# Expert activations of three blocks in fp16 parts, and the row maxima of sixteen heads moved in one piece

### Which function is being tuned?

```python
# A
qkv = x @ qkv_w.T + qkv_b;  q, k = rope(q), rope(k)
x = layernorm(x + softmax(q @ k.T * HD ** -0.5) @ v @ proj_w.T + proj_b)
# B
q, k, v = split(layernorm(x, ln1_w) @ c_attn_w)
y = x + softmax(causal(q @ k.T / sqrt(HD))) @ v @ c_proj_w
# M
xf = layernorm(y, ln2_w)
rw, sel = top_k(softmax(xf @ router_w), 2);  rw = rw / rw.sum(-1)
h = gelu(einsum('nc,ecf->enf', xf, w1e))        # all 8 experts
y_all = einsum('enf,efc->nec', h, w2e)
out = layernorm(x + y + (y_all[sel] * rw).sum(1))
```

### What does the change do?

Three of the four "up" steps of a unit now give `hid` as a high and a low fp16 part: ScalarE applies Gelu twice to the same PSUM banks (into the f32 `hid_f` and into the fp16 high part), and VectorE (9 steps) or GpSimd (3 steps, the first of units 0 to 2) subtracts to get the low part. `w2` is scaled by 64 and split in the same way by the new step "W split 4" for 12 of its 16 blocks, the gates are divided by 64, and "down" makes each of those products as three fp16 ones; the fourth block stays one f32 product. The maxima of all sixteen heads go through one "mt" step and one DMA, save for A's unit 0 and B's unit 3, which keep two. The pack DMAs start as soon as the high parts are there, in another order, `tmp` has four buffers and not two, and ORDER is another list.

```diff
@@ -84,6 +85,12 @@
 A_STEPS = {(s, k) for s in "AB" for k in ("v", "mt", "exp", "pv", "ot")} | {("M", "logits"), ("M", "up")}
 P_STEPS = {("W", "busy")}
 BUSY_PRODUCTS = 6
+HALVED = {("A", 0), ("B", UNITS - 1)}
+
+SPLIT_UPS = 3
+NS = SPLIT_UPS * NF // UPS
+WHOLE = 3
+GATED = 4
 
 
...
@@ -147,6 +154,9 @@
     steps = order_of(ORDER)
     d_at, a_at, pt_at, first_bank, before = places(steps)
 
+    split_ups = [x for x in steps if x[1] == "up" and x[3] < SPLIT_UPS]
+    vector_lows = {x for x in split_ups if x[2] == UNITS - 1 or x[3] > 0}
+
     x_v = x.rearrange("(n t p) c -> n p t c", t=TILES, p=P)
     out_v = out.rearrange("(n t p) c -> n p t c", t=TILES, p=P)
...
@@ -169,7 +179,8 @@
         wb = sb("wb", [P, 2, 3, C], f16)
         w1s = sb("w1s", [P, 2, E * F], f16)
         rts = sb("rts", [P, 2, E], f16)
-        w2s = sb("w2s", [P, NF, C])
+        w2s = sb("w2s", [P, 2, NS, C], f16)
+        w2x = sb("w2x", [P, NF - NS, C])
         projs = {"A": sb("proj_as", [P, C]), "B": sb("proj_bs", [P, C])}
         bcol = sb("bcol", [P, 4])
         bv = sb("bv", [C, 1])
...
@@ -212,13 +223,16 @@
         ve = each("ve", [P, 2, TILES])
         rstd = each("rstd", [P, 2, TILES])
 
-        hid = each("hid", [P, NF, T], n=2)
-        tmp = each("tmp", [P, E, C], n=2)
+        hid = each("hid", [P, 2, NS, T], f16, n=2)
+        hid_x = each("hid_x", [P, UPS, T], n=2)
+        hid_f = each("hid_f", [P, UPS, T], n=WHOLE)
+        tmp = each("tmp", [P, E, C], n=GATED)
 
         rt_f = sb("rt_f", [P, E])
         early = pt[PT_SLOTS - 1][:, :, :].rearrange("p h n -> p (h n)").rearrange("p (g c) -> p g c", c=C)
         wa_f, wb_f = early[:, 0:5, :], early[:, 5:8, :]
-        w1_f = [x[:, :, :].rearrange("p e c -> p (e c)") for x in tmp]
+        w1_f = [x[:, :, :].rearrange("p a n -> p (a n)") for x in hid_f[0:2]]
+        w2_f = [x[:, :, :] for x in tmp[0:2]]
         lg = each("lg", [P, TILES, E])
         ahead = sb("ahead", [P, TILES * E, E])
         rank = each("rank", [P, TILES, E])
...
@@ -300,6 +318,24 @@
         def a_done(*step):
 
             return a_at[step] + 1
+
+        def low_made(*step):
+
+            mine = step in vector_lows
+            ups = [x for x in split_ups if (x in vector_lows) == mine]
+            return vector_low if mine else pool_low, ups.index(step) + 1
+
+        def joins(u, h):
+
+            return sum(2 if ("B", w) in HALVED else 1 for w in range(u)) + h + 1
+
+        def head_rows(s, u, q, pair):
+
+            if (s, u) in HALVED:
+                at = HALF * (q // 2) + J * pair + q % 2
+                return slice(at, at + 3, 2)
+            at = HALF * pair + q
+            return slice(at, at + J + 1, J)
 
         def max_chunk(c):
 
@@ -324,12 +360,14 @@
                     if s == "A":
                         sp.wait_ge(scaled[u], 2)
                         for w in range(2):
-                            sp.wait_ge(parted[w], u + 1)
+                            sp.wait_ge(highs[w], u + 1)
                     else:
                         sp.wait_ge(a_free, a_done("A", "exp", u, CHUNKS - 1))
                         sp.wait_ge(d_free, d_done("B", "qk", u))
                     flat = qs[u][:, :, :, :].rearrange("p w a n -> p (w a) n")
-                    for part, halves in enumerate((slice(0, 4, 2), slice(1, 3), slice(0, 4, 3))):
+                    for part, halves in ((0, slice(0, 4, 2)), (2, slice(0, 4, 3)), (1, slice(1, 3))):
+                        if s == "A" and part > 0:
+                            sp.wait_ge(parted[part - 1], u + 1)
                         sp.dma_start(qk[u][part:P:LANES, :, :, :].rearrange("p q w n -> p (q w) n"), flat[:, halves, :]).then_inc(packed[s][u], 16)
                 if step == "load":
                     k, pairs = LATE_LOADS[u]
@@ -339,7 +377,10 @@
 
                     h = args[1]
                     sp.wait_ge(a_free, a_done(s, "mt", u, h))
-                    sp.dma_start(qk[u][DATA:P:GROUP, 2 * h:2 * h + 2, 0, :], mt[u][:, h, :]).then_inc(mrows[s][h][u], 16)
+                    if (s, u) in HALVED:
+                        sp.dma_start(qk[u][DATA:P:GROUP, 2 * h:2 * h + 2, 0, :], mt[u][0:HALF, h, :]).then_inc(mrows[s][h][u], 16)
+                    else:
+                        sp.dma_start(qk[u][DATA:P:GROUP, :, 0, :], mt[u][:, 0, :]).then_inc(mrows[s][0][u], 16)
                 if step == "end":
                     sp.wait_ge(out_done, u + 1)
                     sp.dma_start(out_v[u], z[u][:, :, :]).then_inc(out_stored, 16)
@@ -392,9 +433,27 @@
                         if (u, w) == (0, 1):
                             continue
                         pool.wait_ge(d_free, d_done("A", "qk", u, w))
-                        link(pool.tensor_tensor(qs[u][:, w, 0, :], rot[:, w, 0, :], rot[:, w, 1, :], ALU.add))
+                        pool.tensor_tensor(qs[u][:, w, 0, :], rot[:, w, 0, :], rot[:, w, 1, :], ALU.add).then_inc(highs[w], 1)
+                        pool.wait_ge(highs[w], u + 1)
                         link(pool.tensor_tensor(rot[:, w, 0, :], rot[:, w, 0, :], rot[:, w, 1, :], ALU.add))
                         pool.tensor_tensor(qs[u][:, w, 1, :], rot[:, w, 0, :], qs[u][:, w, 0, :], ALU.subtract).then_inc(parted[w], 1)
+                if at == ("W", "split", 4):
+
+                    pool.wait_ge(loaded["w2"], loads_of["w2"])
+                    for i in range(2):
+                        n = (w2_parts[i].stop - w2_parts[i].start)
+                        pool.tensor_scalar(w2_f[i][:, 0:n], w2_f[i][:, 0:n], W2_SCALE, 0.0, ALU.mult, ALU.add).then_inc(w2_scaled, 1)
+                    pool.tensor_scalar(w2x[:, :, :], w2_f[1][:, NS - NF // 2:NF // 2], W2_SCALE, 0.0, ALU.mult, ALU.add).then_inc(w2_split, 1)
+                    for i in range(2):
+                        n = (w2_parts[i].stop - w2_parts[i].start)
+                        pool.wait_ge(w2_high, i + 1)
+                        pool.tensor_tensor(w2s[:, 1, w2_parts[i], :], w2_f[i][:, 0:n], w2s[:, 0, w2_parts[i], :], ALU.subtract).then_inc(w2_split, 1)
+                if at in split_ups and at not in vector_lows:
+
+                    c = args[1]
+                    pool.wait_ge(a_free, a_done(*at))
+                    chunk = slice(UPS * c, UPS * (c + 1))
+                    pool.tensor_tensor(hid[u % 2][:, 1, chunk, :], hid_f[(SPLIT_UPS * u + c) % WHOLE][:, :, :], hid[u % 2][:, 0, chunk, :], ALU.subtract).then_inc(pool_low, 1)
                 if (s, step) == ("A", "xpb"):
 
                     pool.wait_ge(d_free, max(d_done("A", "in", u), d_done("W", "bias", 0)))
...
@@ -460,6 +519,11 @@
                     for i in range(2):
                         last = act.activation(w1s[:, 0, half_of(i, E * F)], w1_f[i], ACT.Copy, scale=lnw["M"][:, 0:1])
                     last.then_inc(high_w, 1)
+                if at == ("W", "split", 4):
+                    act.wait_ge(w2_scaled, 2)
+                    for i in range(2):
+                        n = (w2_parts[i].stop - w2_parts[i].start)
+                        act.activation(w2s[:, 0, w2_parts[i], :], w2_f[i][:, 0:n], ACT.Copy).then_inc(w2_high, 1)
                 if step == "in":
 
                     act.wait_ge(d_full, d_at[at] + 1)
@@ -476,7 +540,8 @@
                         last = act.activation(pairs[:, :, to:to + HD], ps[:, 0:T].rearrange("p (m s d) -> p m s d", s=2, d=HD)[:, :, i, :], ACT.Copy)
                     last.then_inc(a_free, 1)
                 if step == "mt":
-                    act.activation(mt[u][:, args[1], :], ps[0:HALF, 0:T], ACT.Copy, scale=-1.0 / MSCALE).then_inc(a_free, 1)
+                    n = HALF if (s, u) in HALVED else H
+                    act.activation(mt[u][0:n, args[1], :], ps[0:n, 0:T], ACT.Copy, scale=-1.0 / MSCALE).then_inc(a_free, 1)
                 if step == "exp":
                     if pt_at[at] == PT_SLOTS - 1:
 
@@ -498,8 +563,16 @@
                     act.activation(ot[u][:, :], ps[:, 0:T], ACT.Copy).then_inc(a_free, 1)
                 if step == "up":
                     c = args[1]
+                    n = SPLIT_UPS * u + c
                     src = ps[:, :].rearrange("p (c n) -> p c n", c=UPS)
-                    act.activation(hid[u % 2][:, UPS * c:UPS * (c + 1), :], src, ACT.Gelu).then_inc(a_free, 1)
+                    if c == SPLIT_UPS:
+                        act.activation(hid_x[u % 2][:, :, :], src, ACT.Gelu).then_inc(a_free, 1)
+                    else:
+                        if n >= WHOLE:
+
+                            act.wait_ge(*low_made("M", "up", (n - WHOLE) // SPLIT_UPS, (n - WHOLE) % SPLIT_UPS))
+                        act.activation(hid_f[n % WHOLE][:, :, :], src, ACT.Gelu)
+                        act.activation(hid[u % 2][:, 0, UPS * c:UPS * (c + 1), :], src, ACT.Gelu).then_inc(a_free, 1)
 
         @block.tensor
         def _(pe):
...
@@ -591,17 +664,18 @@
                     h = args[1]
                     if (s, u, h) == ("A", 0, 0):
                         pe.wait_ge(consts, CONSTS)
```

(95 more changed lines are left out.)

45 lines of the change are left out of this document (15 added, 30 removed).

### What does the profiler show before the change?

How to read it: one execution, slowest core, us unless ns; L and a number is a source line. 1 busy time by engine, 2 the same in 40 slices (tenths; PEclk the granted TensorE clock), 3 DMA queues, 4 the chain that set the end, 5 groups by cost and what they waited for, 6 DMA issues and landing times.

```text
span 187.5 us, 4745 instructions; the slowest of 8 cores (183.0 to 187.5 us)
## 1 busy us (share of the span) xinstructions
PE 171.9 (92%) x1917; PEld 115.4 (62%) x1917; DVE 139.8 (75%) x288; ACT 101.6 (54%) x168; POOL 82.1 (44%) x130
## 2 busy tenths in 40 slices
PE   8649899969989999988999999999999999999993
PEld 5436444334334544445544545568889999999992
DVE  7669999996696788899999997774476315722494
ACT  3213166765786685878848688889770360422000
POOL 2196935442400430416834466467003832816642
PEclk9979999995795899999999999999999999999999
DMA  5711020205200052201301101220000000000012
GB/s 97 206 48 45 0 85 26 73 7 145 57 4 2 1 143 57 87 1 32 112 4 57 34 19 47 52 60 0 5 0 3 0 0 3 0 0 3 0 30 84
DMA packets 12088, 7.66 MB, mean 41 GB/s; under 512 B 1953, under 2 KB 11938, under 8 KB 12066
## 3 DMA queue, kind: packets, MB, share of 16 engines
q1 hardware_dynamic: 11778, 7.02, 13.3%
q10 hardware_dynamic: 288, 0.33, 1.0%
HBM read 3.61 MB, written 0.52 MB: 22 GB/s over the span
## 4 chain that ended last, share of the span: by engine, by line
PE 63%; DVE 27%; DMA 3%; ACT 3%; issue 2%; POOLq 0%; POOL 0%; ACTq 0%; DVEq 0%
PE psum L509 17%; PE psum L676 13%; PE psum L627 11%; DVE mx L782 8%; DVE mx L785 6%; PE psum L611 5%; PE psum L583 5%; PE psum L587 3%; DMA pt<-in_w_a 3%; PE psum L514 3%; PE psum L646 2%; ACT pt L486 2%; DVE z L713 2%; PE psum L636 2%; DVE rot L764 1%
## 5 line engine op out<-in xcount | busy, mean ns | idle before, releaser
L486 ACT ACTIVATE pt<-psum 128x1024 f32<-128x1024 f32 (+1 forms) x64 | 56.8, 915 | 12.1 <-PE psum L611 11.7
L782 DVE TENSOR_REDUCE mx<-psum 128x4 bf16<-128x1024 f32 x32 | 37.8, 1220 | 4.9 <-PE psum L583 4.7
L627 PE MATMUL psum<-pt,v 128*32 128x256 f32 (+1 forms) x512 | 32.5, 375 | 0.1
L785 DVE TENSOR_REDUCE mx<-psum 128x6 bf16<-128x768 f32 x32 | 29.7, 953 | 3.8 <-PE psum L587 3.7
L417 POOL TENSOR_TENSOR rstd<-ve,halfc 128x2 f32<-128x2 f32 (+1 forms) x11 | 9.2, 835 | 49.1 <-DVE ve L805 32.3
L676 PE MATMUL psum<-w2s,hid 128*128 128x128 f32 x256 | 29.3, 275 | 0.0
L407 POOL TENSOR_SCALAR_AFFINE_SELECT pt<-pt 128x512 f32<-128x512 f32 x32 | 21.5, 682 | 17.9 <-ACT pt L486 17.3
L676 PEld LDWEIGHTS psum<-w2s,hid 128*128 128x128 f32 x256 | 28.9, 192 | 0.0
L583 PE MATMUL psum<-qk 31*128 31x256 f16 (+1 forms) x256 | 22.8, 265 | 2.1 <-DVE mx L782 1.0
L502 ACT ACTIVATE hid<-psum 128x1024 f32<-128x1024 f32 x16 | 16.3, 1025 | 14.5 <-PE psum L509 14.5
L611 PE MATMUL psum<-qk 32*128 32x256 f16 (+1 forms) x256 | 21.7, 272 | 1.3 <-DVE mx L782 0.7
(11 more groups left out here) (110 smaller groups left out, 223.1 us busy)
## 6 DMA issues: line engine op xcount, KB each, us to landing
qk<-qs SPq DMA_DIRECT2D x24, 128.0 KB, 2.2
tmp<-in_w SPq DMA_DIRECT2D x8, 128.0 KB, 3.1
w2s<-in_w SPq DMA_DIRECT2D x8, 128.0 KB, 2.6
xin<-in_x SPq DMA_DIRECT2D x4, 128.0 KB, 5.1
out<-z SPq DMA_DIRECT2D x3, 128.0 KB, 1.9
ropes<-in_rope SPq DMA_DIRECT2D x1, 256.0 KB, 4.9
qk<-mt SPq DMA_DIRECT2D x16, 4.0 KB
pt<-in_w_a ACTq DMA_DIRECT2D x1, 192.0 KB, 5.3
```

The costliest lines, as they stand in the source:

```text
L486: act.activation(pt[pt_at[at] % PT_SLOTS][:, :, 0:n], src, ACT.Exp, scale=SCALE).then_inc(a_free, 1)
L627: last = pe.matmul(ps[32 * j:32 * j + 32, start:T], v[u][:, kt, 2 * (J * (q // 2) + j) + q % 2, :], probs, start=kt == 0 and q % 2 == 0, s ...
L782: dve.tensor_reduce(mx[u][:, 1:3, heads], ps[:, :].rearrange("p (h t n) -> p t h n", t=TILES, h=2), AX.X, ALU.max).then_inc(d_free, 1)
L785: dve.tensor_reduce(mx[u][:, :, heads], blocks, AX.X, ALU.max).then_inc(d_free, 1)
```

### How fast was the old version?

| what | us |
|---|---|
| median of 3 runs | 188.13 (188.1 to 188.75) |
| the profiled execution's own time | 189.22 |
| its span on the slowest core (7) | 187.5 |
| spans of the eight cores | 183.0 to 187.5 |

### What was expected?

From about 140 us on TensorE was taken to set the pace. 188.1 - 3.1 (down products) + 0.5 (Gelus) - 1.5 (attention stages, packs) + 0.7 (splitting w2) = 184.7 us, range 181.0 to 188.6.

### What happened to the run time?

New time over old: 0.9719, so faster.

| kernel | median us | ratio to the kernel before, 95% interval |
|---|---|---|
| before | 188.24 (188.1 to 188.75, 4 runs) | 1 |
| after | 183.38 (181.64 to 183.74, 4 runs) | 0.9719 [0.9673, 0.9765] |

The change made the kernel 4.9 us faster. The profiled execution took 183.74 us; its span on the slowest core (1) is 182.0 us, and the eight cores span 178.4 to 182.0 us. Some executions of every kernel here run longer on a few cores that show a lower TensorE clock; the ratios leave these out, the medians of the experiments include them.

What follows compares the result with a forecast made beforehand.

Steps and rivals of the forecast that it cites:

- TensorE's down products: From about 140 us on: three fp16 products replace each of 96 f32 ones, saving 0.9 to 5.1 us, taken as 3.1.
- The Gelu pairs: Late chunks may wait for doubled Gelus on ScalarE, 2.05 us against 1.31 us of TensorE; charged 0.5 us.
- the late chunks: Where TensorE was said to possibly wait for doubled Gelus, 2.05 us against its 1.31 us; charged 0.5 us.
- The attention part: Attention stages: six fewer ScalarE moves of the maxima, mostly hidden, and earlier packs shortening the opening; gain 1.5 us.
- The w2 split: Near 95 us: about 8 us of GpSimd scaling and splitting, with ScalarE waiting before further exponentials; cost 0.7 us.
- The way to a slower kernel: Exposed weight loads remove the product saving and splitting w2 delays masks and ScalarE by 4 us: about 190 us; slower 0.13.
- exposed weight loads: In the down products: three fp16 products would cost the 0.224 us of one f32; part of the slower case.

Runs made afterwards that it cites:

- the attention part alone: The changed kernel with the experts as before (one f32 Gelu a step, f32 products, no splitting of w2): 188.1 us, ratio 0.9953.
- the expert part alone: The kernel before plus the fp16 down products, doubled Gelus and splitting of w2, in the old ORDER with w2 loads moved ahead: 198.86 us, ratio 1.0455.

### Why was the prediction right, and where it was wrong?

The prediction gave 184.7 us (181.0 to 188.6), a gain of 3.4 us; 183.4 us was measured, a gain of 4.9 us. Direction and main cause were right. Three of its terms had another size, one had the right size by another mechanism, and that the sum came within 1.3 us is in part luck: the products were taken 1.8 us too small and the Gelus 0.7 us too cheap.

1. **TensorE's down products: the cause of the gain, and mis-sized.** The step said that stage M runs at TensorE's pace and that three fp16 products in place of one f32 save 0.9 to 5.1 us, and took 3.1 us with 64 ns an fp16 product. In the new trace they follow each other every 55.8 ns (36 in 2.01 us), three take 0.167 us against 0.224 us, a down block 2.96 against 3.57 us, and eight blocks save 4.9 us. With products of the old cost put back into the changed kernel and all else kept, it took 188.3 us, as much as before (188.24 us), and the stretch from the first down product to the end grew from 44.1 to 48.8 us. This is the main cause, shown: the time of these products is the whole gain, and the other terms cancel among themselves. The 64 ns came from the spacing of six products between other steps; the lower bound of the rows, 57 ns, was the right one for long runs. Why short groups are spaced wider no run here shows.

2. **The Gelu pairs: right in kind, too small.** Charged at 0.5 us; without the twelve f32 Gelus the stretch from the last maximum of stage B to the end was 65.9 us and not 67.2, 1.2 to 1.3 us shorter. The place is not the late chunks, as I argued: 1.0 us of it lies at the seam of stages B and M, at 117 to 130 us, where ScalarE still has the last exponentials and TensorE idles 1.7 us.

3. **The attention part: 0.9 us alone, where 1.5 was taken.** The step took 1.5 us for fewer moves of the maxima and earlier packs. With the experts as before and all of the attention part and the new list kept, the kernel took 0.9953 [0.9914, 0.9992] of the time before, some 0.9 us less. The opening is shorter, as forecast: the first maximum starts at 14.8 to 15.7 us on the eight cores, before at 15.5 to 17.8 us. Stage A's last maximum (the start of VectorE's last reduction there) comes about 5 us earlier, 59.7 or 60.3 against 64.9 us, but at a like granted clock of 0.89 from 30 to 60 us it is 62.7 against 64.9 us, with VectorE busy 27.2 of the 30 us and not 29.6, where it had 26.5. So, by one pair of cores, 2.2 us of the changed kernel's 5.2 come at a like clock and 3.0 us go with the clock: before, all eight cores had a granted clock under 0.95 from 30 to 60 us, with the attention part, alone or in the whole change, six of eight had 1.00. Whether the change or chance kept that clock was not isolated. With the attention part alone nothing of the early end is left on a core (183.5 against 183.4 us). Behind stage A's last maximum TensorE had 2.8 us more of its own work and 1.9 us more idle time, 1.2 us of which is a wait for the last Gelu. The changed kernel does not have that wait, since it needs the fourth Gelu of a unit only for its f32 products: the prediction did not see that the two parts help each other in this way. How much of the 0.9 us is the joined move, how much the list and how much the packs stays open; a run with the maxima in halves again took 200.0 us, with two late packs on its chain that its list had put behind the extra moves, and shows only that stage A's maxima took 1.2 us longer.

4. **The w2 split: the right size by another mechanism.** I charged 0.7 us for GpSimd's scaling and ScalarE's copy near 95 us holding up the exponentials. The last B maximum starts at 111.2 us with the split (core 5) and without it (core 3), but these two cores start their first maximum at 14.8 and 15.4 us. From the last A to the last B maximum every core takes 51.5 or 51.6 us with it and 50.9 us without: it costs 0.6 us. The reductions of the two cores are 0.6 us apart up to the one at 88.6 and 89.2 us, and 0.1 us or less from 90.9 us on, so it is lost in between. The changed kernel, core 5 (start us, us, engine, line, what), with GpSimd's scaling and VectorE's join of the maxima:

```profile
89.56 1.63 POOL L445 TENSOR_SCALAR tmp<-tmp 128x1024 f32<-128x1024 f32 x2
```

```profile
89.61 1.01 DVE L873 TENSOR_TENSOR mx<-mx 128x16 bf16<-128x16 bf16 x1
```

and the join in the kernel without the split, core 3:

```profile
90.20 0.17 DVE L837 TENSOR_TENSOR mx<-mx 128x16 bf16<-128x16 bf16 x1
```

The join took 1.01 us beside GpSimd's scaling and 0.17 us without it, on all eight cores, and TensorE idles 0.39 us for what VectorE makes next. ScalarE's copy, of which the step was afraid, delays little here:

```profile
92.83 0.37 ACT L544 ACTIVATE mt<-psum 16x256 f16<-16x256 f32 x1 [0.28 <-PE psum L673]
93.11 1.56 ACT L526 ACTIVATE w2s<-tmp 128x1024 f16<-128x1024 f32 x2
```

GpSimd has scaled what it copies by 91.2 us, and ScalarE comes to it at 93.1 us straight from the maxima. GpSimd's part is 5.5 us in all (1.63, 0.62 and 3.25), not 8. In the old list the same step went with 5 us more in stage B (last A to last B maximum 55.5 against 50.6 us before); with it moved to stage A that stretch was 50.6 us again.

5. **The way to a slower kernel** was named as exposed weight loads plus a delay of masks and ScalarE by the w2 split, at about 190 us (its terms, 188.1 + 0.5 - 1.5 + 4, make 191.1). The weight loads stay hidden: three fp16 products take 0.167 us and not 0.224. The delay by ScalarE and GpSimd happens in the old list: with the expert part alone the kernel there took 1.0455 [1.0356, 1.0554] of the time before, some 197 us, with the Gelu pairs and their subtracts on the chain from 129 to 136 us. So the expert part is what earns, but only in a list that keeps its extra work off the chain; that list and the attention part alone earn half a per cent.

The terms as measured, 4.9 of products, plus 1.2 for the wait for the last Gelu that goes, plus 0.9 for the attention part and its list, less 1.2 to 1.3 for the Gelu pairs, less 0.6 for the w2 split, make 5.1 to 5.2 us, beside 4.9 us between the medians (4.4 to 6.2 by the interval of the ratio).

### What carries over to other kernels?

In a stretch where TensorE never idles, price a change by its start-to-start time in a long run of the same shape, not by a short group between other steps. Before a gain of one stage is added to a sum, ask which engine's total sets the end: 4.6 us won in stage A with the experts as before, more than half of it with the clock, came back as 2.8 us of TensorE's products left for later and 1.9 us more of its idle time. The added work of a cheaper product (second activations, subtracts, splits) is nearly free only where the list lets it run ahead; in another list the same change made the kernel about nine microseconds slower. And where two kernels are compared stage by stage, compare stretches and not only instants: the last maximum of stage B at 111.2 us with and without the w2 split hid 0.6 us, since the two cores had started their maxima 0.6 us apart.

### What did the runs show of the hardware?

- The clock differs from core to core under one program, and the slowest core sets the time. In the changed kernel core 6, granted 0.89 from 30 to 60 us, ended 3.0 us behind core 5 with 1.00 there: it stood at 1.2 GHz from 53.3 to 60.1 us. What TensorE had done until then does not tell the two apart: on either core it was busy 5.4 of the 6.4 us up to 53.3 us. Before, every core fell to 1.2 GHz at some point between 40 and 45 us; on core 1 that was at 40.4 us, after 4.8 busy us of 6.4, with no idle gap over 0.62 us among them. The Trainium skill says of the clock ("TensorE: Matmul & The Clock Gate", section "What's actually happening") that "the default state is throttled, and activity releases the throttle"; the sum of idle time does not order the kernels here, as TensorE of the changed kernel was idle 19.0 us of the span on core 5 and kept 1.00, and before it was idle 14.9 us on core 1 at 0.98.
- VectorE and GpSimd hold each other up on some operations on tiles in SBUF. In the changed kernel all eight cores show the same: a VectorE subtract of 128x1024 that starts 0.1 us behind a GpSimd subtract of 2.15 us takes 3.15 us, where those that meet no GpSimd operation take 1.21 to 1.23 us; a GpSimd add of 128x512 that starts just behind such a VectorE subtract takes 2.2 us, where the other five take about 1.27 us. The join of the maxima beside GpSimd's scaling of w2 (1.01 us, and 0.17 us in the kernel without the scaling) is the case that a run isolates.
